# TensorE's order inside three attentions: score step, turns, value products by single key tiles

## What was changed

In each of the three loops a score step is now issued before the turns of the same place, and value products are issued by single key tiles (4 matmuls) where they were issued by two (8 matmuls). The tables are new; `LATE_TURNS` names turns that are issued after the value products of a place. In the third attention the mask matmuls of score step 0 come before turn 3 and turn 2, which have changed places. Three calls of `keep_warm` in the first attention's turns 9, 11 and 15 are gone (one matmul each), and the four before the third attention's turn 2 have become two before its turn 3. The first and the third attention turn the outputs of three units back to tokens before the last value products, where it was two, and the third uses other banks for it. ScalarE copies a unit's output at other places (`EVACUATED`).

```diff
@@ -303,15 +303,16 @@
         DVE_MOVED = ((1, 1, 1, 1, 1, 1, 1, 1, 1, 1, 1, 1, 1, 1, 1, 1, 1, 1, 1, 1, 1, 1, 1, 1),
                      (1, 1, 1, 1, 1, 1, 1, 1),
                      (0, 0, 0, 0, 0, 0, 0, 0, 0, 0, 0, 0))
-        TURNS_MADE = ((7, 8, 9, 11, 12, 14, 15, 17, 18, 20, 21, 23, 23, 24, 24, 24),
-                      (4, 6, 8, 8),
-                      (5, 6, 8, 9, 11, 12, 12, 12))
-        VALUES_MADE = ((0, 0, 0, 0, 1, 1, 2, 2, 3, 3, 4, 4, 5, 5, 6, 8),
-                       (0, 1, 2, 4),
-                       (0, 0, 0, 2, 4, 4, 5, 8))
-        EVACUATED = ((15, 22, 32, 32),
+        TURNS_MADE = ((8, 8, 9, 11, 12, 14, 15, 17, 18, 20, 21, 23, 23, 24, 24, 24),
+                      (6, 7, 8, 8),
+                      (5, 7, 9, 11, 11, 12, 12, 12))
+        LATE_TURNS = ({12: 24}, {}, {1: 8, 4: 12})
+        VALUES_MADE = ((0, 0, 0, 0, 1, 2, 3, 4, 5, 6, 7, 8, 10, 12, 12, 16),
+                       (0, 2, 4, 8),
+                       (0, 2, 4, 6, 8, 8, 12, 16))
+        EVACUATED = ((16, 24, 28, 32),
                      (4, 6, 8, 8),
-                     (7, 11, 16, 16))
+                     (6, 10, 14, 16))
         ROWS_LATE = (1, 1, 1)
         ROWS_AT_ONCE = (0, 0, 1)
 
@@ -366,18 +367,16 @@
 
             return slots(i, TURNS[i].index(("rows", g, 0)) + 1)
 
-        MASKS_AFTER_ROWS = False
-
         def score_place(i, s):
 
             if i == 2 and s in FREE_BANKS:
                 return FREE_BANKS[s]
             return (4, 5, 7)[s % 3]
 
-        TOKENS_EARLY = 2
-        FILLS = {(0, 0): 3, (0, 2): 3, (0, 5): 1, (0, 6): 1, (0, 9): 1, (0, 11): 1, (0, 15): 1, (1, 0): 2, (1, 2): 2, (2, 1): 3, (2, 2): 4}
+        TOKENS_EARLY = (3, 2, 3)
+        FILLS = {(0, 0): 3, (0, 2): 3, (0, 5): 1, (0, 6): 1, (1, 0): 2, (1, 2): 2, (2, 1): 3, (2, 3): 2}
         VALUE_BANK = (6, 6, 6, 3)
-        TOKEN_BANK = ((0, 1, 2, 6), (0, 1, 2, 6), (2, 7, 0, 1))
+        TOKEN_BANK = ((0, 1, 2, 6), (0, 1, 2, 6), (2, 7, 6, 0))
         FREE_BANKS = {12: 0, 13: 1, 14: 4, 15: 5}
 
         block = ctx.enter_context(nc.Block())
@@ -1117,15 +1116,11 @@
                                   Kop[i][head_rows(j), pair, :], start=True, stop=True)
                 last.then_inc(a.max_ps, 1)
 
-            def score_step(i, n):
-
-                a = A[i]
-                g, t = divmod(n, a.steps)
-                banks = [score_place(i, s) for s in (2 * n, 2 * n + 1)]
-                kt = t * a.tiles
-                if i != 2 or t == 0 and MASKS_AFTER_ROWS:
-                    pe.wait_ge(a.turn_done, rows_done(i, g))
-                for j, bank in enumerate(banks):
+            def score_banks(i, n):
+
+                a = A[i]
+                kt = n % a.steps * a.tiles
+                for j, bank in enumerate(score_place(i, s) for s in (2 * n, 2 * n + 1)):
                     s = 2 * n + j
                     earlier = [m for m in range(s) if score_place(i, m) == bank]
                     if earlier:
@@ -1143,6 +1138,15 @@
                                plane[rows, kt * P:(kt + a.tiles) * P].rearrange("p (k q) -> p k q", q=P)
                                .unsqueeze(2).to_broadcast([rows.stop - rows.start, a.tiles, a.pairs, P]),
                                start=True, stop=False, skip_group_check=True)
+
+            def score_step(i, n):
+
+                a = A[i]
+                g, t = divmod(n, a.steps)
+                banks = [score_place(i, s) for s in (2 * n, 2 * n + 1)]
+                kt = t * a.tiles
+                if i != 2 or n:
+                    score_banks(i, n)
                 pe.wait_ge(a.turn_done, rows_done(i, g))
                 for c in range(a.tiles * a.pairs):
                     k, p = divmod(c, a.pairs)
@@ -1153,29 +1157,26 @@
                         if c == a.tiles * a.pairs - 1:
                             last.then_inc(a.score_ps, 1)
 
-            def value_step(i, n):
+            def value_step(i, n, kt):
 
                 a = A[i]
                 g, t = divmod(n, a.steps)
                 u = g // a.groups
                 pe.wait_ge(a.exp_done, 2 * (n + 1))
-                if n == a.groups * a.steps - 1 - (a.steps - 1):
-
-                    bank_left(i, VALUE_BANK[u])
-                    pe.wait_ge(v_masked if i == 0 else a.v_ready, a.nk)
-                elif t == 0 and VALUE_BANK[u] == VALUE_BANK[u - 1]:
-
-                    pe.wait_ge(a.o_ready, a.u0 + u)
-                elif t == 0:
-
-                    pe.wait_ge(a.turn_done, slots(i, len(TURNS[i])))
-                for kt in range(t * a.tiles, (t + 1) * a.tiles):
-                    for h in range(HU):
-                        c, p = divmod(h // 2, a.pairs)
-                        at = (2 * (c * a.steps + t) + h % 2) * BANK + ((kt - t * a.tiles) * a.pairs + p) * a.nq
-                        last = mm(PS[32 * h:32 * h + VW, VALUE_BANK[u], 0:a.nq], Vop[i][:, kt, u * HU + h, :],
-                                  prob[:, u % 2, at:at + a.nq], start=kt == 0, stop=kt == a.nk - 1)
-                if t == a.steps - 1:
+                if kt == 0:
+                    if u == 0:
+                        bank_left(i, VALUE_BANK[u])
+                        pe.wait_ge(v_masked if i == 0 else a.v_ready, a.nk)
+                    elif VALUE_BANK[u] == VALUE_BANK[u - 1]:
+                        pe.wait_ge(a.o_ready, a.u0 + u)
+                    else:
+                        pe.wait_ge(a.turn_done, slots(i, len(TURNS[i])))
+                for h in range(HU):
+                    c, p = divmod(h // 2, a.pairs)
+                    at = (2 * (c * a.steps + t) + h % 2) * BANK + ((kt - t * a.tiles) * a.pairs + p) * a.nq
+                    last = mm(PS[32 * h:32 * h + VW, VALUE_BANK[u], 0:a.nq], Vop[i][:, kt, u * HU + h, :],
+                              prob[:, u % 2, at:at + a.nq], start=kt == 0, stop=kt == a.nk - 1)
+                if kt == a.nk - 1:
                     last.then_inc(a.pv_done, 1)
 
             def to_tokens(i, u):
@@ -1219,9 +1220,10 @@
                 build(2, 0, 4)
                 turn_step(2, 0)
                 turn_step(2, 1)
+                pe.wait_ge(mask1_ready, 3)
+                score_banks(2, 0)
+                turn_step(2, 3)
                 turn_step(2, 2)
-                turn_step(2, 3)
-                pe.wait_ge(mask1_ready, 3)
 
             STARTED = (7, 4, 4)
 
@@ -1230,22 +1232,26 @@
                 a = A[i]
                 (start_cross0, start_self, start_cross1)[i]()
                 made, valued, steps = STARTED[i], 0, UNITS * a.groups * a.steps
-                last_of_unit = [n for n in range(steps) if n // a.steps % a.groups == a.groups - 1]
+                value_tiles = [(n, n % a.steps * a.tiles + k) for n in range(steps) if n // a.steps % a.groups == a.groups - 1
+                               for k in range(a.tiles)]
                 for n in range(steps):
+                    score_step(i, n)
                     for turn in range(made, TURNS_MADE[i][n]):
                         turn_step(i, turn)
                     made = TURNS_MADE[i][n]
-                    score_step(i, n)
                     if n == steps - 1:
 
                         pe.wait_ge(a.turn_done, slots(i, len(TURNS[i])))
-                        for u in range(TOKENS_EARLY):
+                        for u in range(TOKENS_EARLY[i]):
                             to_tokens(i, u)
-                    for value in last_of_unit[valued:VALUES_MADE[i][n]]:
-                        value_step(i, value)
+                    for value in value_tiles[valued:VALUES_MADE[i][n]]:
+                        value_step(i, *value)
                     valued = VALUES_MADE[i][n]
+                    for turn in range(made, LATE_TURNS[i].get(n, made)):
+                        turn_step(i, turn)
+                    made = LATE_TURNS[i].get(n, made)
                 keep_warm(TAIL_FILLS[i][0], 5)
-                for u in range(TOKENS_EARLY, UNITS):
+                for u in range(TOKENS_EARLY[i], UNITS):
                     to_tokens(i, u)
                 keep_warm(TAIL_FILLS[i][1], 5)
                 pe.wait_ge(a.norm_done, a.u0 + UNITS)
```

## The program it belongs to

```python
# x: (4, 256, 128), ctx_1024: (4, 512, 128), 16 heads of 8
x = x + _L0_xattn_ref(_layernorm(x), ctx_1024, mask_BxS2_bk0, ...)   # 256 queries, 512 keys
x = x + _L0_ffn_ref(_layernorm(x), ...)                              # self attention 256 keys, then experts of 256
x = x + _L1_xattn_ref(_layernorm(x), ctx_1024, ctx_1024, mask_BxSxS2_bk1, ...)   # 512 keys
x = x + _L1_ffn_ref(_layernorm(x), ...)                              # experts of 512

# an attention, for each head:
logits = jnp.einsum('bhsd,bhtd->bhst', q, k)
logits = jnp.where(mask[:, None, :, :], MASK_FILL, logits)
score = jax.nn.softmax(logits, axis=-1)
attn = jnp.einsum('bhst,bhtd->bhsd', score, v)
```

## Baseline

| what | before |
|---|---|
| time, median of 3 | 140.88 us (140.5 to 148.74) |
| the profiled execution | 141.1 us |
| its span, slowest core (core 1) | 139.3 us |
| spans of the cores | 132.2 to 139.3 us |
| TensorE matmuls busy | 122.1 us (88%), 1136 |
| VectorE busy | 79.0 us (57%) |
| ScalarE busy | 76.0 us (55%) |
| GpSimd busy | 32.2 us (23%) |
| 56 exponentials of `prob` (line 586) | 596 ns each, the first at 26.2, the last ending near 113 us |
| TensorE waiting for an exponential before a score matmul | 4.3 us, 7 times |

### Its profile

One profiled execution on the slowest core, in us unless ns is written; L12 is line 12 of the kernel. 1 busy time (PEld: TensorE's weight loads), 2 busy tenths in 40 slices (PEclk: granted clock), 3 DMA queues, 4 the chain that ended last, 5 costly groups with the idle time before them and its releaser, 6 DMA issues.

```text
span 139.3 us, 3000 instructions; the slowest of 8 cores (132.2 to 139.3 us)
## 1 busy us (share of the span) xinstructions
PE 122.1 (88%) x1136; PEld 72.6 (52%) x1136; DVE 79.0 (57%) x240; ACT 76.0 (55%) x182; POOL 32.2 (23%) x70
## 2 busy tenths in 40 slices
PE   7999799778886879987877999988899999999993
PEld 2566333233232324553533999442236466999992
DVE  1406859998885124369544756446896033687500
ACT  4376489987777822448740660133275751499600
POOL 8889899920000002072001001100000001000000
PEclk9999999999999999999999988888888888888888
DMA  3898993000000000003348999200000000000000
GB/s 68 193 184 182 263 263 113 0 0 0 5 2 0 5 0 0 0 0 118 75 107 188 383 305 308 77 0 2 0 0 5 0 5 0 0 7 0 0 0 19
DMA packets 7486, 10.02 MB, mean 72 GB/s; under 512 B 680, under 2 KB 4784, under 8 KB 7472
## 3 DMA queue, kind: packets, MB, share of 16 engines
q1 hardware_dynamic: 7056, 9.44, 24.9%
q10 hardware_dynamic: 416, 0.39, 0.8%
HBM read 9.37 MB, written 0.46 MB: 71 GB/s over the span
## 4 chain that ended last, share of the span: by engine, by line
PE 66%; DVE 14%; ACT 11%; issue 4%; DMA 3%; DVEq 0%; ACTq 0%
PE PS L1176 10%; PE PS L1016 9%; PE PS L1320 9%; PE PS L1342 6%; PE PS L1151 6%; ACT prob L586 5%; DVE mst L792 4%; PE PS L1116 4%; PE PS L1335 3%; PE PS L1071 3%; DMA pack_fold<-in_fold 3%; DVE mst L794 3%; PE PS L1142 2%; DVE junk L788 2%; PE PS L1107 2%
## 5 line engine op out<-in xcount | busy, mean ns | idle before, releaser
L586 ACT ACTIVATE prob<-PS 128x512 f32<-128x512 f32 x56 | 30.6, 596 | 13.9 <-PE PS L1151 13.8
L1016 PE MATMUL PS<-warm 128*128 128x512 bf16 x98 | 29.7, 424 | 1.1 <-POOL warm L450 0.9
L792 DVE TENSOR_REDUCE mst<-PS 128x1 bf16<-128x512 f32 x32 | 20.1, 686 | 2.0 <-PE PS L1116 1.6
L432 POOL TENSOR_TENSOR rs<-mv,minus_half 128x1 f32<-128x1 f32 (+1 forms) x5 | 2.9, 579 | 78.2 <-DVE mv L714 78.2
L1151 PE MATMUL PS<-Qop,Kop 64*128 64x128 bf16 (+1 forms) x160 | 11.3, 246 | 6.4 <-ACT prob L586 4.3
L1016 PEld LDWEIGHTS PS<-warm 128*128 128x128 bf16 x98 | 10.1, 110 | 12.0 <-issue 5.6
L1176 PE MATMUL PS<-prob,Vop 128*9 128x128 f32 (+1 forms) x320 | 15.7, 329 | 0.5 <-ACT prob L586 0.3
L1151 PEld LDWEIGHTS PS<-Qop,Kop 64*128 64x128 bf16 x160 | 5.4, 96 | 13.4 <-DVE mst L792 5.4
L1116 PE MATMUL PS<-Kop,Qop 64*128 64x512 bf16 (+1 forms) x64 | 11.1, 368 | 1.1 <-ACT Qop L572 0.6
L1320 PE MATMUL PS<-xT,w1s 128*128 128x128 f32 x80 | 12.1, 300 | 0.0
L628 ACT ACTIVATE hid<-PS,w1s 128x128 f32<-128x128 f32 x40 | 10.9, 362 | 1.4 <-PE PS L1320 1.3
(11 more groups left out here) (212 smaller groups left out, 178.9 us busy)
## 6 DMA issues: line engine op xcount, KB each, us to landing
w1s<-in_w SPq DMA_DIRECT2D x1, 2064.0 KB, 11.3
w2s<-in_w SPq DMA_DIRECT2D x1, 2048.0 KB, 18.3
w1s<-in_w SPq DMA_DIRECT2D x1, 1032.0 KB, 9.0
w2s<-in_w SPq DMA_DIRECT2D x1, 1024.0 KB, 11.6
Kop<-kept_k SPq DMA_DIRECT2D x12, 64.0 KB
pack_middle_rows<-in_middle_rows SPq DMA_DIRECT2D x1, 584.0 KB, 9.8
pack_middle<-in_middle SPq DMA_DIRECT2D x1, 448.0 KB, 8.6
kept_k<-kparts SPq DMA_DIRECT2D x1, 384.0 KB, 2.7
```

Source lines behind the costliest of these rows:

```text
L586: S.activation(prob[:, u % 2, (2 * k + s % 2) * BANK:(2 * k + s % 2 + 1) * BANK], PS[:, score_place(i, s), :], ACT.Exp, scale=a.exp_scale) ...
L792: V.tensor_reduce(mst[:, g, b, column:column + 1], PS[:, bank, :], AX.X, ALU.max).then_inc(a.turn_done, 1)
L1016: mm(PS[:, bank, :], repeated(P), repeated(BANK), start=True, stop=True)
```

## Expected

The prediction took VectorE to bound the first attention's loop and TensorE the third attention. Gains of 0.7 + 0.1 + 0.7 + 0.9 = 2.4 us off 140.88 gave 138.5 us, range 136.7 to 140.6.

## Measured

Run time went down by 1.1%.

| what | before | after |
|---|---|---|
| time, median (lowest to highest) | 140.72 us (140.5 to 148.74) | 138.95 us (138.85 to 139.93) |
| ratio after to before, 95% interval | | 0.9887 (0.9844 to 0.9929) |
| span of the profiled core | 139.3 us | 137.1 us |
| first attention, first maximum to turning of its output, clock at 1.00 | 31.7 us | 29.7 us |
| the same on a core with a fall to 0.50 there | | 30.6 to 30.8 us |

The kernel is 1.1% faster, clear of the measurement's interval. In one execution some cores, often those of one die, run at a lower clock than the others and take longer, so the ratio compares executions in like state (the medians alone give 0.9874) and stages are compared between cores of like clock. The stages in the table start and end at the same instructions in both kernels; within a stage and a clock they repeat to about 0.2 us from core to core.

What follows compares the result with a forecast made beforehand.

Steps and rivals of the forecast that it cites:

- at most the 0.24 us of VectorE's idle time per group: First attention's loop: reordering TensorE's work gives back at most this, 1.2 us over five groups; 0.7 us counted.
- the first turns would stand behind waiting scores: First attention: first turns stand behind scores that wait for banks, so 0.7 us is counted of at most 1.2.
- the strongest case against the forecast: Denser work in the first two attentions drops the clock to 0.81 some 15 us earlier, costing about 3.5 us: 142.0 us.
- Second attention: 0.1 us: Second attention's loop: it has only four score steps, so 0.1 us is counted as gain.
- masks and turn 3 off the path: Third attention: both move ahead of VectorE's four maxima, 1.0 us off the path, some 0.3 us returning as a wait.
- three exponentials on the chain: Third attention: the chain stops 1.8 us for them; value products from the second step cover about half, 0.9 us.

## Looking back

### Why the prediction was right or wrong

The forecast was 138.5 us with a range of 136.7 to 140.6 us, and the kernel took 138.95 us for 140.72 (ratio 0.9887, 0.9844 to 0.9929). The time was right. Of the four terms behind it, the first was far too small, the second too small and the two on the third attention too large, and the clock cost time in another way than I had named.

**The main cause** of the gain is that the first attention's value products are issued in pieces of 4 matmuls, one key tile each, instead of 8 at every second score step. With pieces of 8 all of them stood in every second gap between score steps, and in the other gap TensorE sat idle 0.64 us until an exponential freed a bank; with pieces of 4 there was no such wait. With pieces of 4 alone, the turns still ahead of the scores, the three warming matmuls kept, and ScalarE's copies and the tokens as in the change, the stage from the first maximum to the turning of the output took 29.9 us for 31.7. Of these 1.86 us, 1.28 us were gained before the first copy starts, so it is not the copies that set the new pace; behind the last exponential the stage even took 3.63 us for 3.40, with the third unit turned back to tokens early.

**The other parts of the first attention do not add up.** All figures are of cores without a fall of the clock. With pieces of 8, the score step's new place (with the earlier copies and tokens) took the stage to 30.85 us, and the kernel before without its three warming matmuls took 31.5 us. With pieces of 4 the new place made it slower: 30.28 us with the three matmuls kept, against 29.86 us with the turns ahead. Dropping the matmuls then won 0.6 us, 0.2 us for each, and gave the changed kernel's 29.7 us. So the new place and the missing matmuls together are worth 0.2 us, one being a loss and the other a gain. Small pieces and no warming matmuls, with the turns ahead, was not tried. The kernel with pieces of 4 alone took 138.66 us in all (138.26 to 139.96), no more than the changed kernel's 138.95 us, on another occasion.

**First attention: "at most the 0.24 us of VectorE's idle time per group", 0.7 us in all.** The mechanism was right, the size wrong. VectorE is the bound, but it was read from a busy time of 2.76 us in a group of 3.00, and back to back it needs 2.59. A row of maxima lasts 0.69 us in the records and the next one starts 0.60 us after it began, and an addition of rows starts before the last maximum's record has ended. Four maxima and an addition fit into 2.59 us. The kernel before had shown it once: its third rows were added 2.59 us after its second, with no pause of VectorE between them. By the Trainium skill, "Perfetto Trace Analysis", section "Optimizing Scalar/DVE Operations", the profiled latency of such an instruction has a write acknowledgement in it that overlaps with the next instruction; the trace agrees, with 0.69 us for 0.60. The ceiling was thus 0.41 us for a group, and without the early fall the stage gave 2.0 us. The forecast's remark that the first turns would stand behind waiting scores was right: the third rows came 10.05 us after the first maximum for 9.44 before.

**The clock.** I had put a fall into the strongest case against the forecast, as a result of denser work: the one from 1.00 to 0.81, some 15 us earlier. It did not come so: it began at 79 us for 81 before, about as much earlier as the work ahead of it had shortened. What came is another: TensorE's granted clock falls to 0.50 (1.2 GHz for 2.4) for 3.4 us in the first attention, behind a stretch with little work. Two stretches of 4 us in the changed kernel, first on core 5, which had the fall, then on core 6, which had not (us, then PE, PEld, DVE, ACT and POOL busy, PEclk, DMA share, GB/s):

```profile
26.00:30.00 4.00, 2.42 (x24) 1.09 (x24) 3.48 (x8) 3.79 (x8) 2.03 (x2) 0.89 0.00 0
30.00:34.00 4.00, 4.00 (x38) 0.94 (x38) 3.32 (x7) 2.44 (x5) 0.00 (x0) 0.68 0.00 0
```

```profile
26.00:30.00 4.00, 2.25 (x22) 0.83 (x22) 3.48 (x8) 3.93 (x8) 2.45 (x2) 1.00 0.00 0
30.00:34.00 4.00, 3.97 (x48) 1.24 (x48) 4.00 (x8) 3.45 (x7) 0.00 (x0) 1.00 0.00 0
```

TensorE is busy 2.42 and 2.25 of 4.00 us on the two cores before 30 us; on one the clock is 0.68 in the next 4 us. The fall takes 1.0 us from the stage (30.7 us for 29.7). In the changed kernel 38 of 48 records of a core had a fall of this kind, in the first attention or just behind it, and in the kernel before 8 of 160 on two chips. The slowest core of all six executions of the changed kernel had it, so the kernel kept 1.0 of the 2.0 us. By the Trainium skill, "TensorE: Matmul & The Clock Gate", section "What's actually happening", the array's clock is gated by how busy it has been; the trace agrees in kind, with the fall behind the sparse stretch. Between 6 and 10 us after the first maximum TensorE was busy 2.59 to 2.75 us before and 2.45 us after the change. With small pieces and the turns still ahead of the scores it was 2.93 to 3.09 us, none of 8 cores fell in this stage in the profiled execution, and 7 of 24 records of a core had an early fall anywhere. That the sparse stretch alone decides isn't shown: cores of one kernel with the same stretch differ, and moving one turn forward did not fill it and left all 8 cores with the fall.

**Second attention: 0.1 us.** It gave 0.4 us, 13.0 to 12.6. Of that, 0.15 us was also there when only the first attention had the new order, and why is open.

**Third attention, masks and turn 3 off the path: 0.7 us.** This step failed. With the masks alone moved ahead of the first rows, in the kernel before, the stage took 22.20 us for 22.22. The work had left a stretch where VectorE sets the pace: the second rows were added 9.16 us after the stage's start either way, and TensorE waited 0.70 us for a maximum instead. Turn 3 did not move ahead of the four maxima at all: it and two warming matmuls wait for the third one, and the first rows then wait for them. With the first rows ahead of turn 3 again the stage took 21.9 us for 22.1, so that swap cost 0.2 us.

**Third attention, three exponentials on the chain, half of 1.8 us recovered: 0.9 us.** This step failed too, and it contradicted a number beside it: the same stretch showed TensorE busy 6.09 of 6.20 us. A piece of the chain under ScalarE says that the next matmul of the chain could not have started earlier; it doesn't say that TensorE was idle meanwhile, for it was issuing turns and masks. The last exponential of the stage starts 19.46 us after its start where it was 19.34 us before: the loop gained nothing. The 0.1 us that the stage gave stand behind that exponential (2.66 us for 2.88), where the third unit's output is now turned earlier. With the first rows ahead of turn 3 again the whole of the new order gave 0.3 us.

The sum as measured on the slowest cores is 1.0 + 0.4 + 0.1 = 1.5 us; the medians differ by 1.77 us, and the cores with both falls had a median span of 137.1 us where the kernel before had 138.6 us with the late fall alone. The rest of the medians' difference isn't traced. The forecast's 2.4 us came near by luck: terms that were 1.3 and 0.3 us too small, against a fall of the clock that cost 1.0 us and 1.5 us more than the third attention gave.

### What to carry to other kernels

Where one engine feeds two others in turn, look at the gaps between its feeding steps, not at their mean: here all of the filler work stood in every second gap and the engine idled 0.64 us in the other, and halving the pieces won 1.9 us of a stage of 31.7 us, while putting the score steps first on top of that cost 0.4 us. Parts that each gain on the old kernel need not gain on each other, so try each one also on the new kernel. Take the ceiling of an engine from the start-to-start spacing of its back-to-back instructions, since busy time counts tails that overlap with the next one (2.76 us busy in a group, 2.59 us needed). Before work is moved off an engine, ask what sets the pace in that very stretch, and before order is changed at the head of a loop, ask whether TensorE still has enough to do there to keep its clock.

### What the runs showed of the hardware that was not expected

- A fall of the granted clock to 0.50 lasted 3.4 us and cost 1.0 us in a stage that is otherwise bound by VectorE; between the first and the second attention the same fall cost 1.6 us (9.65 us for 8.05 from the turning of the first output to the next stage).
- The same kernel on cores with the same work has the fall or not: in the changed kernel's profiled execution two cores had none, five had it in the first attention, one after it.
- The late fall to 0.81 differed between two chips. On one chip the kernel before had a mean clock of 0.91 to 0.92 on 42 of 56 records of a core, on the other 0.92 to 0.93 on 12 of 104; there the kernel with one turn of the first attention moved forward, which had it on none of 32, took 133.6 us in all.
- The late fall need not take a whole die: in the profiled execution of the kernel before, cores 0 and 1 had it and cores 2 and 3 had not.
- The fall to 0.50 can last far longer. In the profiled execution of the kernel before, core 3 fell at 18.5 us, ahead of its first maximum, and stayed at 0.50 for 17.1 us, though TensorE was busy 4.00 of 4.00 us between 26 and 30 us; the first attention took 36.9 us where the others took 31.7. In the kernel without the three warming matmuls one core did the same for 20.5 us and took 38.1 us.
